# A first weight split and the input's halves made earlier, a norm one round later, and a new order of VectorE's round

## The edit

The split of W_Q0 on ScalarE moves ahead of the squarings, and the squarings go one place later: the second follows the transposes, the last follows V1, and the kernel row's product follows V2. The high halves of batch 0's normed input are made on ScalarE behind D0 and D2, and the low halves on GpSimd ahead of round -1. The splits of the experts' first two weights, of W_IN and of R's low half, and the norm of batch 1 (first step), each move by a round or two; the bias units B may start in round 6 and the third Q in round 5. On VectorE a round's own units now come last, behind the gate's and the norm's steps.

```diff
--- before.py
+++ after.py
@@ -53,7 +53,7 @@
 def plan():
 
     steps = {t: [] for t in range(-2, END + 1)}
-    at, xh, ln = {}, {0: -1}, {0: -1, 1: 5}
+    at, xh, ln = {}, {0: -1}, {0: -1, 1: 6}
     for t, row in FIRST.items():
         steps[t] = [(k, 0, i) for k, i in row]
         at.update({u: t for u in steps[t]})
@@ -82,9 +82,9 @@
         if kind == "V":
             return max(after(("T", b, 1), 2), 32 * b - 18 if b > 1 else 0)
         if kind == "Q":
-            return max(after(("T", b, 1), 1), 32 * b - 10 if i < 2 else 32 * b + 6 if b else 7)
+            return max(after(("T", b, 1), 1), 32 * b - 10 if i < 2 else 32 * b + 6 if b else 5 if i == 2 else 7)
         if kind == "B":
-            return 5
+            return 6
         if kind == "Z":
             return max(xh[b] + 5, 4) if b in xh else END
         if kind == "Y":
@@ -173,7 +173,7 @@
 UNIT = {(u.kind, u.b, u.i): u for units in AT.values() for u in units}
 
 
-KRYLOV = {("T", 1): (2, 3), ("D", 0): (4,), ("D", 1): (5,), ("D", 2): (6,), ("D", 3): (7,)}
+KRYLOV = {("T", 1): (1, 2), ("D", 0): (3,), ("D", 1): (4,), ("D", 2): (5,), ("D", 3): (6,)}
 
 
 GATE = [("m", "DVE", 0), ("s", "POOL", 0), ("e", "ACT", 1), ("z", "DVE", 2), ("r", "DVE", 2), ("g", "POOL", 2),
@@ -633,9 +633,8 @@
             e.wait_ge(s_id, 2)
             e.wait_ge(s_init, 1)
             idle_turns(16)
-            for s in range(2):
-                krylov(s)
-                idle_turns(2)
+            krylov(0)
+            idle_turns(2)
             for t in range(-1, END):
                 if 0 <= t < STEPS:
                     score(t)
@@ -649,14 +648,14 @@
                         for s in KRYLOV.get((u.kind, u.i), ()):
                             krylov(s)
                             idle_turns(3 * (u.kind == "T"))
-                    if t == 0 and (u.kind, u.i) == ("V", 0):
-                        krylov(8)
-                    if t == 0 and (u.kind, u.i) == ("V", 1):
+                    if t == 0 and u.kind == "V" and u.i < 2:
+                        krylov(7 + u.i)
+                    if t == 0 and (u.kind, u.i) == ("V", 2):
                         e.wait_ge(s_kv, 17)
                         e.wait_ge(s_ct, 4)
                         e.matmul(TB[:, 1, :], ct, V0[:, :], start=True, stop=True).then_inc(s_kr, 1)
-                if 0 <= t < 8 and not AT[t]:
-                    idle_turns(4)
+                if 0 <= t < 4 and not AT[t]:
+                    idle_turns(6)
 
         @block.scalar
         def _(e):
@@ -775,16 +774,15 @@
                 e.copy(V0[:, m:2 * m], P[0:17, 0:m]).then_inc(s_kv, 1)
 
             def at_start(t):
-                if t == 0:
-                    split(W_E0)
-                elif t == 1:
+                if t == 1:
                     e.wait_ge(s_bw, 2)
                     e.copy(bst, bwr).then_inc(s_wh, 1)
-                    split(W_E1)
-                elif t == 2:
                     e.wait_ge(s_rr[0], 64)
                     e.wait_ge(s_rr[1], 64)
                     e.copy(Rh[:, :], Rraw).then_inc(s_Rh, 1)
+                    split(W_E0)
+                elif t == 2:
+                    split(W_E1)
                     e.wait_ge(s_srs, 48)
                     e.copy(sst[0:68, :], sraw).then_inc(s_sh, 1)
                 elif t == 3:
@@ -841,12 +838,14 @@
                     if t == -1:
                         for s in KRYLOV.get((u.kind, u.i), ()):
                             krylov(s)
-                        if (u.kind, u.i) == ("T", 1):
-                            split(W_VG)
-                            split(W_QK)
-                    if t == 0 and (u.kind, u.i) == ("V", 0):
-                        krylov(8)
-                    if t == 0 and (u.kind, u.i) == ("V", 1):
+                            if u.kind == "T":
+                                split((W_VG, W_QK)[s - 1])
+                        if u.kind == "D" and u.i % 2 == 0:
+                            x_hi(0, u.i)
+                            x_hi(0, u.i + 1)
+                    if t == 0 and u.kind == "V" and u.i < 2:
+                        krylov(7 + u.i)
+                    if t == 0 and (u.kind, u.i) == ("V", 2):
                         e.wait_ge(s_kr, 1)
                         e.wait_ge(s_id, 3)
                         e.copy(kp[:, 256:768], TB[:, 1, :]).then_inc(s_kp, 1)
@@ -862,7 +861,7 @@
                     y_hi(b, d)
                 for b, d in y_read(t - 4):
                     tanh(b, d)
-                for b in range(NB):
+                for b in range(1, NB):
                     if 0 <= t - XH[b] < 4:
                         x_hi(b, t - XH[b])
                 for b, name in gate_at(t, "ACT"):
@@ -1028,11 +1027,10 @@
                                     ALU.mult).then_inc(s_xn, 1)
 
             def at_start(t):
-                if t == 2:
+                if t == 3:
                     e.wait_ge(s_Rh, 1)
                     e.tensor_tensor(Rl[:, :], Rraw, F(Rh[:, :]), ALU.subtract).then_inc(s_Rl, 1)
-                elif t == 3:
-                    split(W_IN)
+                elif t == 4:
                     e.wait_ge(s_wh, 1)
                     e.tensor_tensor(bst[64:68, :], bwr[64:68, :], F(bst[64:68, :]), ALU.subtract).then_inc(s_sl, 1)
                     e.wait_ge(s_sh, 1)
@@ -1071,16 +1069,14 @@
                     unit(UNIT["D", 0, 3])
                 if 0 <= t < STEPS:
                     largest(t)
+                if t == 5:
+                    split(W_IN)
                 for s in (3, 2, 1, 0):
                     for b, d in y_read(t - s - 1):
                         conv(b, d, s)
                 for u in early(t):
                     if u.kind != "D":
                         unit(u)
-                for u in late(t):
-                    unit(u)
-                    if t == -1 and (u.kind, u.i) == ("T", 1):
-                        split(W_VG)
                 for b, d in y_read(t - 5):
                     e.wait_ge(s_th, 4 * b + d + 1)
                     e.scalar_tensor_tensor(out=th[:, :], in0=th[:, :], scalar=1.0, in1=ys[:, d % 2, :], op0=ALU.add,
@@ -1094,6 +1090,10 @@
                     elif 3 <= t - LN[b] < 5:
                         layer_norm(b, 2 * (t - LN[b]) - 1)
                         layer_norm(b, 2 * (t - LN[b]))
+                for u in late(t):
+                    unit(u)
+                    if t == -1 and (u.kind, u.i) == ("T", 1):
+                        split(W_VG)
                 at_start(t)
             e.wait_ge(*freed("P", NB - 1, NG - 1))
             e.wait_ge(s_mt, max(UNIT["O", NB - 1, 3].item, UNIT["M", NB - 1, 15].item) + 2)
@@ -1173,6 +1173,10 @@
                         grow(u.item + k, u.b, u.i % 4 if u.kind == "M" else 2 * (u.i % 2) + k)
                 elif u.kind == "P" and u.i < NG - 1:
                     add_attention(u.i)
+
+            def x_lo(b, a):
+                e.wait_ge(s_xh, 4 * b + a + 1)
+                e.tensor_tensor(xln[:, a, :], xn[:, a, :], F(xhn[:, a, :]), ALU.subtract).then_inc(s_xl, 1)
 
             e.memset(mhalf[:, :], -0.5).then_inc(s_hp, 1)
             e.memset(ident[:, :], 0.0).then_inc(s_id, 1)
@@ -1208,12 +1212,12 @@
             e.tensor_tensor(bwr, bwr, binr, ALU.mult).then_inc(s_bw, 1)
             e.wait_ge(s_bw, 1)
             e.tensor_tensor(bwr, bwr, cbr, ALU.add).then_inc(s_bw, 1)
+            for a in range(4):
+                x_lo(0, a)
             for t in range(-1, END + 1):
-                for b in range(NB):
-                    a = t - XH[b] - 1
-                    if 0 <= a < 4:
-                        e.wait_ge(s_xh, 4 * b + a + 1)
-                        e.tensor_tensor(xln[:, a, :], xn[:, a, :], F(xhn[:, a, :]), ALU.subtract).then_inc(s_xl, 1)
+                for b in range(1, NB):
+                    if 0 <= t - XH[b] - 1 < 4:
+                        x_lo(b, t - XH[b] - 1)
                 for u in early(t) + late(t):
                     unit(u)
                 for b, name in gate_at(t, "POOL"):
@@ -1223,9 +1227,9 @@
                         e.wait_ge(s_ve, b + 1)
                         e.wait_ge(s_xn, 4 * b)
                         e.tensor_tensor(rs[:, :], ve[:, :], mhalf[:, :], ALU.pow).then_inc(s_rs, 1)
-                if t == 1:
+                if t == 2:
                     split(W_E0)
-                elif t == 2:
+                elif t == 3:
                     split(W_E1)
                 elif t == 4:
                     split(W_E2)
```

## What the kernel has to compute

```python
x = L0_attn_x                                     # (8, 512, 256) fp32
xn = layernorm(x)
return x + ssm_branch(xn) + ffn_branch(xn)

# ssm_branch
u = xn @ W_in + b_in                              # (8, 512, 512)
u = causal_depthwise_conv4(u, conv_w) + conv_b
h = tanh(A) h + u_t Bp;  y_t = Cp . h + Dp u_t    # 512 steps, state 16
y = silu(ys) @ W_out + b_out

# ffn_branch
q, k, v = split(xn @ W_qkv + b_qkv)               # 16 heads of 16
attn = softmax(q k^T / 4) v
gate = softmax(xn @ W_gate + b_gate); combine = its top 2 of 8
moe = sum over experts of combine_e * (xn @ W_e + b_e)
return attn + moe
```

## Baseline

| | us |
|---|---|
| time, median of 3 | 788.62 |
| profiled execution: time / span | 787.89 / 786.1 |
| TensorE matmuls busy | 753.9 (96%) |
| VectorE busy | 581.4 (74%) |
| ScalarE busy | 535.4 (68%) |
| GpSimd busy | 387.4 (49%) |
| TensorE busy in 0 to 40 us | 31.59 of 40 |
| TensorE busy in 200 to 300 us | 97.53 of 100 |

### Its profile

One profiled execution on the slowest core, in us unless ns is written; L12 is line 12 of the kernel. 1 busy time (PEld: TensorE's weight loads), 2 busy tenths in 40 slices (PEclk: granted clock), 3 DMA queues, 4 the chain that ended last, 5 costly groups with the idle time before them and its releaser, 6 DMA issues.

```text
span 786.1 us, 13228 instructions
## 1 busy us (share of the span) xinstructions
PE 753.9 (96%) x4404; PEld 453.3 (58%) x4404; DVE 581.4 (74%) x846; ACT 535.4 (68%) x926; POOL 387.4 (49%) x522
## 2 busy tenths in 40 slices
PE   9689999999998999999999999989999999999996
PEld 7457556565555655556555665556655565555553
DVE  6689876976679875887759876698667987568920
ACT  4637766777666767667567775667666776767775
POOL 8445554455444834456346463445444473435654
PEclk9989999999999999999999999999999999999999
DMA  8301201122110221102111121113111121112000
GB/s 272 69 4 44 68 19 28 38 59 78 35 38 13 79 58 41 42 22 82 35 42 42 45 82 31 38 25 95 42 42 43 32 58 39 46 41 69 23 2 27
DMA packets 32465, 39.09 MB, mean 50 GB/s; under 512 B 8513, under 2 KB 18535, under 8 KB 32398
## 3 DMA queue, kind: packets, MB, share of 16 engines
q1 hardware_dynamic: 31418, 37.29, 18.1%
q10 hardware_dynamic: 980, 0.96, 0.6%
HBM read 8.74 MB, written 4.19 MB: 16 GB/s over the span
## 4 chain that ended last, share of the span: by engine, by line
PE 80%; DVE 13%; issue 4%; ACT 3%; ACTq 0%; DVEq 0%
PE PS L464 39%; PE PS L624 12%; PE SB L591 12%; PE TB L608 7%; PE PS L521 5%; DVE mx L1051 4%; PE PS L480 2%; DVE ys L901 2%; DVE xn L1027 1%; PE PS L631 1%; DVE xl L933 1%; DVE qkl L927 1%; DVE ys L897 1%; PE PS L476 1%; DVE th L1086 1%
## 5 line engine op out<-in xcount | busy, mean ns | idle before, releaser
L1051 DVE TENSOR_REDUCE mx<-SB 128x2 f32<-128x1024 f32 x256 | 312.9, 1222 | 141.0 <-PE SB L591 139.9
L1118 POOL TENSOR_TENSOR acc<-acc,mt 128x256 f32<-128x256 f32 x320 | 247.9, 782 | 251.0 <-ACT mt L675 178.9
L830 ACT ACTIVATE Pt<-TB 128x1024 f32<-128x1024 f32 x251 | 257.7, 1027 | 59.3 <-PE TB L608 56.3
L675 ACT ACTIVATE mt<-PS,cpad 128x256 f32<-128x256 f32 x256 | 107.5, 471 | 58.9 <-PE PS L464 58.5
L591 PE MATMUL SB<-kst,qst 48*128 48x512 f32 x512 | 127.9, 496 | 14.6 <-DVE mx L1051 14.3
L624 PE MATMUL PS<-Pt,V 128*17 128x512 f32 x1024 | 122.3, 595 | 0.0
L591 PEld LDWEIGHTS SB<-kst,qst 48*128 48x128 f32 x512 | 47.7, 183 | 125.3 <-DVE mx L1051 75.1
L464 PE MATMUL PS<-weh,xTh 128*128 128x512 f32 x256 | 109.9, 429 | 2.2 <-DVE xTl L914 1.3
L608 PE MATMUL TB<-qst,kst 50*128 50x512 f32 x502 | 101.2, 398 | 1.1 <-ACT Pt L830 1.0
L464 PE MATMUL PS<-wel,xTh 128*128 128x512 f32 x256 | 100.9, 394 | 0.0
L464 PE MATMUL PS<-weh,xTl 128*128 128x512 f32 x256 | 100.6, 393 | 0.0
(11 more groups left out here) (162 smaller groups left out, 1142.6 us busy)
## 6 DMA issues: line engine op xcount, KB each, us to landing
qst<-qkh SPq DMA_DIRECT2D x124, 64.0 KB, 2.3
kst<-qkh SPq DMA_DIRECT2D x124, 64.0 KB, 2.3
out<-acc SPq DMA_DIRECT2D x8, 512.0 KB, 2.8
qst<-qkl SPq DMA_DIRECT2D x62, 64.0 KB, 2.2
kst<-qkl SPq DMA_DIRECT2D x62, 64.0 KB, 2.3
acc<-in_x SPq DMA_DIRECT2D x7, 512.0 KB, 3.9
Bt<-in_wexp SPq DMA_DIRECT2D x2, 512.0 KB, 7.6
raw<-in_wexp SPq DMA_DIRECT2D x2, 512.0 KB, 8.8
```

The costliest lines, as they stand in the source:

```text
L675: return e.activation(mt[:, item % NM, :], P, ACT.Copy, scale=scale)
L830: e.activation(Pt[:, T % NP, :, :], turned_bank(T)[:, :, :], ACT.Exp, scale=0.25).then_inc(s_ex, 1)
L1051: e.tensor_reduce(mx[:, g % 2, 0:2, 4 * jj + a], SB[:, :, :], AX.X, ALU.max).then_inc(s_mx, 1)
L1118: e.tensor_tensor(v, v, mt[:, item % NM, :], ALU.add).then_inc(s_mt, 1)
```

## Measured

The edit hardly moved the run time (-0.23%).

| | before | after |
|---|---|---|
| median time, 20 runs each | 788.9 us (787.75 to 789.5) | 786.61 us (784.69 to 791.92) |
| ratio, 95% interval | | 0.9977 (0.9969 to 0.9985) |
| profiled execution: time / span | 787.89 / 786.1 us | 785.83 / 784.0 us |

The kernel is faster. By the ratio it is 0.23%, 1.8 us (0.0023 of 788.9), half of the 3.6 us that were forecast (788.6 to 785.0); the plain medians differ by 2.3 us. The time lies in the range, but the gain did not come from where the forecast put it.

The account below looks back on a forecast made before the run. TensorE sets the pace over most of the span, but at the start it waits for the first Z unit. From 788.6 us, 3.3 gained, 0.5 taken off that gain and 0.8 added to it give 785.0 us, range 781.6 to 788.8.

Parts of the forecast that it names:

- What bounds the start: Between 35 and 40 us TensorE waits for the first Z unit, held by GpSimd's last low input half (39.45 us); this wait goes.
- What comes next in line: First Z unit then waits for VectorE's low half of R: 36.2 us instead of 39.55, gaining 3.3; second Q read stays 33.77.
- The earlier projections: At the start, the first weight split ahead of a squaring starts projections up to 0.8 us earlier, mostly lost in the same waits.
- What arrives of it: Of the start's 3.3 us, 0.5 is lost to busy VectorE (50 to 60 us) and later norm and bias; fewer waits add 0.8.
- The steady rounds: No arithmetic added; VectorE's new order and the shifted plan may move the time by a microsecond either way.
- The way to the other side: VectorE frees banks later in gate or norm rounds: eight batches at 0.7 us, less 3.3, about 790.9 us; chance of slower 0.14.

## Review

### Why the prediction was wrong

The kernel became 2.3 us faster by the medians (0.23% by the ratio, 0.9969 to 0.9985), where 3.6 us were forecast. The main cause of the measured outcome: the gain comes from the new order on VectorE, a round's own reads behind the gate's and the norm's steps. With the old order put back in the changed kernel the time rose from 786.61 to 790.07 us; with the new order alone, made in the kernel before, it fell from 789.0 to 786.44 us. The work on the start, on which the prediction rested, won 3.1 us by round 5 and lost nearly all of it by round 8 to a second stretch of TensorE at half clock; with six products on TensorE that nobody uses, put into its waits there to hold the clock, the changed kernel took 784.08 us. That the prediction (785.0 us) came within 1.6 us of the time is luck: two misses of 2 to 3 us nearly cancel.

- **What bounds the start.** The prediction said that TensorE waits for the input's last low half on GpSimd, and that this wait goes. Right: the low halves end at 21.4 us instead of 39.45.
- **What comes next in line.** It said VectorE's low half of the Toeplitz matrix R, with the first product of that matrix (Z) at 36.2 us, a gain of 3.3. Right as to what: Z waits for that half. Measured 36.71 us, a gain of 2.84. The step that was off is the assumption that the second Q's read keeps its end at 33.77 us: ScalarE waited 1.25 us for the kernel row's transfers in front of its earlier copy of R, and the read ended at 34.42 us.
- **The earlier projections.** It allowed up to 0.8 us and expected most of it to be lost in the same waits. The first score came 1.17 us earlier (18.87 against 20.04), and the fifth round's maximum was 3.08 us ahead, so little of it got through.
- **What arrives of it.** It took 0.5 us off for VectorE and the later norm and added 0.8 us for fewer waits, a term for which it gave no row; so more than the whole 3.3 us was to arrive. This step failed, by size and by cause. It counted waits only as their own length and left out what a wait does to the clock behind it. The bias matmuls waited 0.67 and 1.29 us for their banks, the clock went to 0.50, and the rounds 7 and 8 stood 5.69 us apart instead of 3.86. The lead shrank from 3.08 to 0.50 us. With the waits filled by six unused products the rounds were 3.41 us apart and 2.5 us came back in the time. The trace of before could have warned: its clock is 0.67 between 35 and 40 us, where TensorE works 0.95 of 5 us.
- **The steady rounds.** It said that the new order may move the time by a microsecond either way, as no arithmetic is added. This term was mis-sized and set at nothing in the sum: it was worth 3.5 us by the run with the order put back and 2.6 us by the run with the order alone. In the old order VectorE waited 1.75 us for ScalarE's copy of Z with five ready gate steps queued behind the wait, which cost TensorE 1.07 us at the next score; the new order saves 1.0 us of it in each of the rounds 117, 149 and 181.
- **The way to the other side.** It said that VectorE frees the banks of Q, V and T late behind gate and norm work, 0.7 us a batch. Losses of that size are there, 0.65 us in round 166 and 0.54 us in round 38 against the kernel with the old order, but not in every batch and not for that reason: the two norm steps, now ahead of the Q read, take 2.12 us instead of 1.43 and 1.70 instead of 1.15, and the next maximum comes that much later. At round 52 the new order is 1.4 us behind, and at the end 2.8 us ahead.

The new places of the bias units, the third Q and the norm counted for little in the prediction, and rightly: with them alone put back in the changed kernel the time was 786.63 us, so they are worth nothing that can be measured. The traces leave one loss unexplained. Without the new order the changed kernel goes from 0.47 us ahead of the kernel before, at round 64, to 0.68 us behind at round 72; in these rounds the plan has one expert unit a round later, but that was not tried by itself. The change also gives TensorE six idle products instead of four in the empty rounds 2 and 3; no run takes these away.

### What to carry to other kernels

On an engine that works in program order, put work that is ready ahead of work that still waits for another engine: five steps of 0.2 us moved into a wait were worth 1 us each time that the next maximum was on the path. Count a pause of TensorE as its length and what the clock takes behind it, and look at the granted clock in fine windows before a lead is carried to the end of the span. A gain early in a full schedule does reach the end, if the next stage does not take it: the kernel with the waits filled was 2.9 us ahead of the one without at round 8, and 2.7 us at the end.

### What the hardware showed that was not expected

- A few idle products can be worth more than they cost: four of them in a wait of 1.29 us and two in one of 0.67 us brought 2.5 us. More of them brought nearly all of it back, to 786.4 us: with more of them in rounds 2 and 3 as well, 1.58 us of a wait in round 6 stayed empty, and the half clock was back. Where the clock falls depends on more than the pause just ahead of it, and none of these runs shows on what: the kernel before had a wait of 1.17 us there too, with TensorE busy for 1.33 us between 45 and 47.5 us, and kept its clock at 1.00 behind it.
- The clock also falls in the steady rounds in some executions: in the trace with only the gate's steps ahead it was 0.66 in 250 to 255 us, with TensorE busy for 4.26 of the 5 us before; in the trace with bias units, third Q and norm put back to their rounds it was 0.70, after 4.58 of 5 us; in the trace of the kernel after it was 1.00 there, after 4.47 of 5 us. One kernel's executions differ in it: of 41 of the kernel before, beside the experiments, 17 had a mean clock of 0.991 or 0.992 (median 789.4 us) and 24 one of 0.994 or 0.995 (median 788.4 us). The kernel after spreads from 784.69 to 791.92 us and the kernel before only from 787.75 to 789.5. "What's actually happening" in "TensorE: Matmul & The Clock Gate" of the Trainium skill says that the count of matmuls at the low clock differs from run to run of one kernel; these mean clocks agree, but no trace here was taken of the same kernel twice.
- A small step of VectorE can grow sixfold beside GpSimd. In the kernel after the step `G<-G,g` of 128x32 took 1.22 us at 37.83 us, while GpSimd's split of an expert weight ran from 36.62 to 38.99 us; the same step took 0.19 us at 380.82 us, with GpSimd idle as it began. It ended at 39.05 us, just behind the split. The Trainium skill's "GPSIMD Engine Reference", section "Specifications", has the two engines share their interfaces to SBUF, with contention for VectorE's instructions of two SBUF inputs; the trace agrees, this step being one.
